# Rotary attention: scores of two heads in the two 64-row halves of the TensorE array, unpadded keys, maxima and subtractions of two score banks together

## The chip, the cores and the metric

The kernel runs on one core of one Trainium2 chip. The metric is the device time of one execution in microseconds (us), lower is better; it is the median of several runs. Engines: PE is TensorE, DVE is VectorE, ACT is ScalarE, POOL is GpSimd, and SP is SyncE, which issues the DMAs.

## The reference

There are 32 batches of 128 tokens with 256 features (x) and a context of the same shape. Two blocks follow one another. The first does a quantised self attention, a quantised cross attention and a gated feed-forward, each with a layer norm ahead and a residual. The second, in which the change lies, is a cross attention with rotary positions (16 heads of 64 features):

```python
q = rope((x @ Wq).reshape(B, S, 16, 64));  k = rope((context @ Wk).reshape(B, S, 16, 64))
v = (context @ Wv).reshape(B, S, 16, 64)
scores = einsum('bhqd,bhkd->bhqk', q / 8, k)
scores = where(mask[:, None, None, :], scores, -1e9)
out = einsum('bhqk,bhkd->bqhd', softmax(scores), v).reshape(B, S, 1024) @ Wo
y = layer_norm(x + out) * ln_gamma + ln_beta
```

All is float32. The mask in the inputs is all ones, but the kernel computes with whatever mask it is given.

## The kernel before, in words

`build` runs the stages one after the other, each over all 32 batches: self attention, cross attention, feed-forward (the first 927 us), a split of the weights of the last stage into high and low parts, and then `rotary_attention` (from 935 us to the end). The x of all batches stays on the chip.

`rotary_attention` is a software pipeline written out by hand. `pipeline` calls `step(t)` on each engine for t = -2 to 38; in step t the engine works on different batches: projections of batch t, turning of the roped q and k of batch t-1 (`S_TR`), scores, maxima, subtractions and exponentials of t-2 (`S_SC`), probabilities, attention times values and the output projection of t-3 (`S_AV`), residual and layer norm of t-4 and t-5. Within a step each engine runs its pieces strictly in the order in which the last lines of its `step` call them. Between engines there are only semaphores: a piece waits (`wait_ge`, `wait_from`) for counts that other pieces raise. So the order of the calls and the waits set everything.

The pieces of a step, with their engines:

- PE: `project_qk(0..3)` and `project_v(0..1)` (six products each, of high and low parts, into banks 1 to 3), `turn_bank("qk", 0..3)` (four transposes each of the roped q or k, into banks 6 and 7 in turn), `scores(0..3)` (banks 4 and 5), `turn_bank("p", 0..3)` (transposes of the probabilities), `turn_x` (next x), `turn_bank("o", 0..1)` (16 products of values and turned probabilities, alternately in the left and the right 64 columns of the array), and `project_output(0..1)`.
- DVE: `denominators` (sums of the exponentials and reciprocals), `rope(0..3)` (two products each with the cosine and sine tables), `row_max(0..3)`, `subtract(0..3)`, `residual`, `tables`, `mask_rows`, `copy_x`, `high_context`, `low_x`.
- POOL: `probabilities(0..3)`, `rope_sum(0..3)`, `low_context`, `last_steps` (end of the layer norm).
- ACT: copies of what PE has written (`turned_bank`, `values`, `high_x`) and `exponentials(0..1)`.

Scores before: a piece `scores(g)` does four heads into one bank. It first writes a mask row for each of the four heads: one product of a matrix of ones with `maskrow`, whose first three rows hold -1e9 in three bfloat16 parts where a key is masked (lines 1327 and 1328). On top it adds, for each head, q times k (line 1331). The turned q of two heads, 64 rows each, lies in one 128-row tile. So that one head's product doesn't see the other's rows, the keys are kept twice, in `kT[:, 0]` with the upper 64 rows zero and in `kT[:, 1]` with the lower ones zero; ACT makes the two copies with the scales `low` and `high` (lines 1232 and 1234). Each product uses all 128 rows. Each float32 product is two instructions in the profile (two weight loads and two MATMUL records), so one group has eight score records.

A group needs its bank read by the subtraction of two groups before (`wait_from(pe, sub_ready, 4 * b + g - 1)`), and DVE then takes its maximum and its subtraction before the next group's, with other pieces between. The mask bytes of a batch come by a small DMA of three rows in each step, and DVE turns them into `maskrow` (line 1031).

Of the kernel before, what the change touches and what calls it, by code (L numbers as in the profile page):

```python
# [5 lines left out]
ALU = mybir.AluOpType  # L6
# [835 lines left out]
def rotary_attention(nc, sh, wq, wk, wv, wo, ctx_dram, maskT_dram, maskrow_dram, neg_dram, out, weights_in):  # L842
# [9 lines left out]
    with stack:  # L852
# [4 lines left out]
        maskrow_u8 = [sb(f"maskrow_u8_{i}", [3, P], U8) for i in range(2)]  # L857
        mcol = sb("mcol", [P, B])
        neg3 = sb("neg3", [3, 1])
# [14 lines left out]
        kT = [sb(f"kT{i}", [P, 2, KE, P]) for i in range(2)]  # L874
# [23 lines left out]
        mask_row_in = [sem(f"mask_row_in{i}") for i in range(2)]  # L898
# [14 lines left out]
        k_odd = sem("k_odd")  # L913
# [51 lines left out]
        def _(sp):  # L965
            sp.dma_start(mask_u8[:, :], maskT_dram).then_inc(mask_in, 16)
            sp.dma_start(neg3[:, :], neg_dram).then_inc(mask_in, 16)

            def step(t, r):
# [5 lines left out]
                b = t  # L975
                if live(b):
                    wait_from(sp, mask_row_ready, b - 1)
                    sp.dma_start(maskrow_u8[r % 2][:, :], maskrow_dram[bass.ds(b * 3, 3), :]).then_inc(
                        mask_row_in[r % 2], 16)
# [11 lines left out]
        def _(dve):  # L991

            dve.memset(ones[:, :], 1.0).then_inc(setup, 1)
            for i in range(2):
                dve.memset(maskrow[i][:, :], 0.0).then_inc(setup, 1)
            dve.wait_ge(setup, 3)
            dve.wait_ge(mask_in, 32)
            dve.tensor_copy(mcol[:, :], mask_u8[:, :]).then_inc(setup, 1)
            dve.wait_ge(setup, 4)
            def step(t, r):  # L1000
# [23 lines left out]


                def mask_rows():
                    b, p = t - 1, (r - 1) % 2
                    if live(b):
                        dve.wait_ge(mask_row_in[p], pair_count(b, r - 1, p))
                        wait_from(dve, scores_done, 4 * (b - 1))  # L1030
                        dve.tensor_scalar(maskrow[p][0:3, :], maskrow_u8[p][:, :], 1.0, neg3[:, 0:1], ALU.subtract,
                                          ALU.mult).then_inc(mask_row_ready, 1)
# [41 lines left out]
                def row_max(g):  # L1074
                    b, p = t - S_SC, (r - S_SC) % 2
                    if live(b):
                        dve.wait_ge(scores_done, 4 * b + g + 1)
                        dve.tensor_reduce(mx[p][:, 4 * g:4 * g + 4],  # L1078
                                          bank_s[g % 2][:, :].rearrange("q (h k) -> q h k", h=4),
                                          AX.X, ALU.max).then_inc(max_ready, 1)  # L1080
# [33 lines left out]

                copy_x()
                denominators()
                rope(0)
                high_context()
                mask_rows()
                row_max(0)  # L1120
                tables()
                subtract(0)
                rope(1)
                row_max(1)
                subtract(1)
                residual()
                row_max(2)
                subtract(2)
                rope(2)
                row_max(3)  # L1130
                low_x()
                subtract(3)
# [5 lines left out]
        def _(pool):  # L1138
            def step(t, r):
# [51 lines left out]
                rope_sum(0)  # L1191
                probabilities(1)
                probabilities(2)
                rope_sum(1)
                low_context()
                probabilities(3)
                rope_sum(2)
                last_steps()
# [5 lines left out]
        def _(act):  # L1204
            low = cst[:, CONST["low"]:CONST["low"] + 1]
            high = cst[:, CONST["high"]:CONST["high"] + 1]

            def step(t, r):
                def values(n):
# [8 lines left out]
                def turned_bank(kind, i):  # L1218
# [4 lines left out]
                    if kind == "qk":  # L1223
                        b, p = t - S_TR, (r - S_TR) % 2
                        pieces = slice(i // 2 * 4, i // 2 * 4 + 4)
                        if i == 0:
                            wait_from(act, scores_done, 4 * (b - 1))
# [46 lines left out]
                turned_bank("o", 0)  # L1274
                values(1)
                exponentials(1)
# [5 lines left out]
        def _(pe):  # L1282
            pe.wait_ge(setup, 4)
# [3 lines left out]
            def step(t, r):  # L1287
# [29 lines left out]
                def scores(g):  # L1317
# [4 lines left out]
                    if g == 0:  # L1322
# [230 lines left out]
```

## Time and profile before

| | us |
|---|---|
| median of 3 runs | 1664.09 |
| lowest, highest | 1663.41, 1664.29 |
| profiled execution, its own time | 1663.97 |
| its span | 1662.2 |
| granted TensorE clock, mean of the span | 0.976 |

The times of single instructions in what follows come from that one profiled execution. The page of the profile gives busy times of each engine over the whole span and in 40 slices; a last-stage slice is any from the 24th on. Busy time isn't additive for PE: a MATMUL record lasts longer than its slot in the pipeline, so what a piece costs PE is the distance from its start to the next piece's start, which the chain of waits and the timeline show.

### The profile page before, as it was taken

The page shows a single profiled execution, that of the slowest core. Times are in us where ns is not written, and L with a number is a line of the kernel's source. Part 1 is how long each engine was busy: PE and PEld are TensorE (multiplying, and loading weights), DVE is VectorE, ACT ScalarE, POOL GpSimd, SP SyncE. Part 2 cuts the span into 40 slices and gives each one's busy share as a digit, 9 for nine tenths or more (in the row PEclk, how much of TensorE's full clock was granted, in tenths as well). Part 3 has the DMA queues.
Part 4 walks back from the last instruction along what each step waited for, and adds up shares of the span by engine and source line. Part 5 has one row for each costly group of instructions (what it writes and reads, how often), then busy time and mean ns, then how long its engine had stood idle before and what let it go on. Part 6 is the DMA issues. An engine that isn't in the chain of part 4 may idle for free. (4 is left out here: it accounts for less than half of the span.)

```text
span 1662.2 us, 37630 instructions
## 1 busy us (share of the span) xinstructions
PE 1580.3 (95%) x12800; PEld 1360.3 (82%) x12800; DVE 1220.5 (73%) x2092; ACT 1012.6 (61%) x1889; POOL 1015.4 (61%) x1108
## 2 busy tenths in 40 slices
PE   5999999689999997999999699999999999999997
PEld 4787777567777776999999688888888888888886
DVE  6999999489999966444444587777777777777764
ACT  4999999399999975434434244444444444444443
POOL 4888988478988973444444245555555555555554
PEclk8999999799999988999999899999999999999999
DMA  9000000000000000000000000000000000000000
GB/s 337 14 1 0 0 0 1 7 20 17 13 16 16 14 4 1 1 1 0 0 0 2 13 10 11 11 13 14 10 13 13 13 13 9 13 13 10 11 7 17
DMA packets 24178, 28.12 MB, mean 17 GB/s; under 512 B 2342, under 2 KB 22950, under 8 KB 23846
## 3 DMA queue, kind: packets, MB, share of 16 engines
q1 hardware_dynamic: 24102, 27.11, 5.0%
q8 instruction: 47, 0.77, 0.2%
q14 instruction: 29, 0.24, 0.0%
HBM read 22.91 MB, written 4.19 MB: 16 GB/s over the span
## 5 line engine op out<-in xcount | busy, mean ns | idle before, releaser
L1146 POOL TENSOR_TENSOR rot_roped<-rot_r 128x512 f32<-128x512 f32 x128 | 164.3, 1284 | 225.3 <-DVE rot_r L1069 225.3
L303 POOL TENSOR_TENSOR a_y<-a_e,a_rows 128x1024 f32<-128x1024 f32 x128 | 240.0, 1896 | 9.1 <-POOL a_rows L297 5.0
L1163 POOL TENSOR_TENSOR rot_e<-rot_e,rot_rows 128x512 f32<-128x512 f32 x128 | 131.6, 1040 | 97.2 <-DVE rot_rows L1042 97.2
L225 DVE TENSOR_REDUCE a_mx<-bank 128x4 f32<-128x512 f32 x256 | 163.4, 676 | 17.0 <-PE bank L502 16.5
L288 POOL TENSOR_TENSOR a_half<-a_e 128x512 f32<-128x512 f32 x128 | 163.2, 1293 | 20.2 <-ACT a_e L395 20.0
L513 PE MATMUL bank<-cst,a_y 128*128 128x128 f32 x1024 | 168.7, 290 | 3.6 <-POOL a_y L303 3.1
L235 DVE TENSOR_TENSOR a_e<-bank,a_mx 128x512 f32<-128x512 f32 x256 | 165.6, 668 | 0.0
L387 ACT ACTIVATE a_pT<-bank 128x512 uint8<-128x512 f32 x256 | 146.9, 604 | 18.7 <-PE bank L513 15.8
L513 PEld LDWEIGHTS bank<-cst,a_y 128*128 128x128 f32 x1024 | 115.9, 144 | 51.3 <-issue 41.2
L73 PE MATMUL bank<-ff_h_high,ff_w_high 128*128 128x256 f32 x512 | 146.6, 286 | 6.4 <-DVE ff_h_low L669 6.4
L395 ACT ACTIVATE a_e<-a_e,a_sc 128x1024 f32<-128x1024 f32 x128 | 147.9, 1156 | 3.3 <-DVE a_e L235 3.2
L754 ACT ACTIVATE ff_gl<-bank,col 128x256 f32<-128x256 f32 x128 | 60.4, 472 | 145.1 <-PE bank L73 145.1
L73 PE MATMUL bank<-ff_h_low,ff_w_high 128*128 128x256 f32 x512 | 146.3, 286 | 0.0
L73 PE MATMUL bank<-ff_h_high,ff_w_low 128*128 128x256 f32 x512 | 146.2, 286 | 0.0
L704 POOL TENSOR_TENSOR ff_g_low<-ff_gated,ff_g_high 128x256 fp32r<-128x256 f32 x128 | 93.4, 739 | 81.2 <-ACT ff_g_high L747 81.1
L1331 PEld LDWEIGHTS bank<-rot_kT,rot_qT 128*128 128x128 f32 x1024 | 134.5, 192 | 4.8
L1331 PE MATMUL bank<-rot_kT,rot_qT 128*128 128x128 f32 x1024 | 134.9, 275 | 0.0
L1078 DVE TENSOR_REDUCE rot_mx<-bank 128x4 f32<-128x512 f32 x128 | 87.2, 681 | 55.6 <-PE bank L1331 55.3
L1384 PE MATMUL bank<-Wo,rot_oT 128*128 128x256 f32 x512 | 122.0, 391 | 0.0
L656 DVE SCALAR_TENSOR_TENSOR ff_gated<-bank,col,ff_gl 128x256 f32<-128x256 f32 x128 | 60.6, 481 | 80.4 <-ACT ff_gl L754 76.2
L502 PE MATMUL bank<-a_ints 32*128 32x256 f16 x512 | 99.6, 278 | 16.6 <-DVE a_e L235 8.6
L1229 ACT ACTIVATE rot_qT<-bank 128x512 f32<-128x512 f32 x64 | 38.2, 598 | 124.8 <-PE bank L1346 124.8
(144 smaller groups left out, 4543.3 us busy)
## 6 DMA issues: line engine op xcount, KB each, us to landing
a_cT<-in_ctxT SPq DMA_DIRECT2D x32, 128.0 KB, 2.0
rot_cT<-in_ctxT SPq DMA_DIRECT2D x32, 128.0 KB, 2.0
out<-rot_fin SPq DMA_DIRECT2D x32, 128.0 KB, 1.7
xs<-in_x SPq DMA_DIRECT2D x1, 3200.0 KB, 17.1
ff_w<-in_ff_w SPq DMA_DIRECT2D x1, 2048.0 KB, 11.7
ff_w<-in_ff_w SPq DMA_DIRECT2D x1, 1024.0 KB, 13.9
Wq<-in_Wq SPq DMA_DIRECT2D x1, 1024.0 KB, 15.8
Wk<-in_Wk SPq DMA_DIRECT2D x1, 1024.0 KB, 11.2
```

The lines of the kernel that those rows point to most:

```text
L73: mm = pe.matmul(out, stationary[a], moving[b], start=start and i == 0, stop=stop and i == 2)
L225: dve.tensor_reduce(mx[p][:, 4 * g:4 * g + 4], bank_s[g % 2][:, :].rearrange("q (h k) -> q h k", h=4), AX.X, ALU.max).then_inc(max_ready, 1)
L235: dve.tensor_tensor(e[p][:, 4 * g:4 * g + 4, :], bank_s[g % 2][:, :].rearrange("q (h k) -> q h k", h=4), mx[p][:, 4 * g:4 * g + 4, None].t ...
L288: pool.tensor_tensor(half[:, hs, :], e[p][:, hs, 0:P // 2], e[p][:, hs, P // 2:P], ALU.add).then_inc(half_ready, 1)
L303: pool.tensor_tensor(y[p][:, hs, :], e[p][:, hs, :], rows[p][:, 2, hs, None].to_broadcast([P, 8, P]), ALU.mult).then_inc(y_ready, 1)
L387: act.activation(level[p][:, g * BANK:(g + 1) * BANK, 0], bank_t[g % 2][:, :], ACT.Copy).then_inc(pT_ready, 1)
L395: act.activation(es, es, ACT.Exp, scale=sc[:, 3:4]).then_inc(exp_ready, 1)
L513: mm = pe.transpose(bank_t[g % 2][:, n * P:(n + 1) * P], y[p][:, 4 * g + n, :], ident)
L1146: pool.tensor_tensor(roped[p][:, n % 2, half * BANK:(half + 1) * BANK], r1[n % 2][:, :], r2[n % 2][:, :], ALU.add).then_inc(rope_ready, 1)
L1163: pool.tensor_tensor(e[p][:, hs, :], e[p][:, hs, :], rows[p][:, 1, hs, None].to_broadcast([P, 4, P]), ALU.mult).then_inc(y_ready, 1)
L1331: mm = pe.matmul(bank_s[g % 2][:, n * P:(n + 1) * P], qT[p][:, h // 2, :], kT[p][:, h % 2, h // 2, :], start=False, stop=(n == 3))
L1384: mm = pe.matmul(bank_x[:, D:2 * D], oT[:, k, :], wo[:, k, :], start=(k == 0), stop=(k == KE - 1))
```

## The change

Mask and scores. `scores(n)` now does eight heads at once, into both banks. The rows are split: `rows[0]` is 0 to 63, `rows[1]` is 64 to 127. Two mask products (ones and maskrow of a half, 64 rows each) open the two banks, and then the heads alternate between the halves, even heads into bank 4, odd heads into bank 5. Turned keys are stored once, as they are; the copies with zeros, their second ACT operation and the semaphore `k_odd` go. The order of heads in `e` becomes even heads ahead of odd ones within each eight, and attention times values reads `pT` accordingly (`slot`). The mask row is now made by ACT, with one Identity activation of 128 rows with scale and bias from `neg`, out of mask bytes that are loaded once for all batches (512 KB, repeated over the 128 partitions) at the start of the stage; rows 0 to 2 and 64 to 66 get the three parts, the others zero. The small DMA in each step goes.

Orders. PE, DVE, POOL and ACT each get a new order of pieces. `project_v(0)` moves ahead of `project_qk(1)` and so gets its own wait for the low context part. `project_qk(3)` moves behind attention times values.

```diff
@@ rotary_attention, tiles and loads
-        maskrow_u8 = [sb(f"maskrow_u8_{i}", [3, P], U8) for i in range(2)]
+        maskall_u8 = sb("maskall_u8", [P, B * P], U8)
-        neg3 = sb("neg3", [3, 1])
+        neg = sb("neg", [P, 2])
-        kT = [sb(f"kT{i}", [P, 2, KE, P]) for i in range(2)]
+        kT = [sb(f"kT{i}", [P, KE, P]) for i in range(2)]
-            sp.dma_start(neg3[:, :], neg_dram).then_inc(mask_in, 16)
+            sp.dma_start(neg[:, :], neg_dram).then_inc(mask_in, 16)
+            sp.dma_start(maskall_u8[:, :], maskrow_dram).then_inc(mask_in, 16)
...
-                b = t
-                if live(b):
-                    wait_from(sp, mask_row_ready, b - 1)
-                    sp.dma_start(maskrow_u8[r % 2][:, :], maskrow_dram[bass.ds(b * 3, 3), :]).then_inc(
-                        mask_row_in[r % 2], 16)
@@ vector
-            for i in range(2):
-                dve.memset(maskrow[i][:, :], 0.0).then_inc(setup, 1)
-            dve.wait_ge(setup, 3)
-            dve.wait_ge(mask_in, 32)
+            dve.wait_ge(mask_in, 48)
...
-                def mask_rows():
-                    b, p = t - 1, (r - 1) % 2
-                    if live(b):
-                        dve.wait_ge(mask_row_in[p], pair_count(b, r - 1, p))
-                        wait_from(dve, scores_done, 4 * (b - 1))
-                        dve.tensor_scalar(maskrow[p][0:3, :], maskrow_u8[p][:, :], 1.0, neg3[:, 0:1], ALU.subtract,
-                                          ALU.mult).then_inc(mask_row_ready, 1)
@@ row_max
-                        dve.wait_ge(scores_done, 4 * b + g + 1)
+                        dve.wait_ge(scores_done, 2 * b + g // 2 + 1)
@@ order of DVE
+                denominators()
                 copy_x()
-                denominators()
+                tables()
+                row_max(0)
+                row_max(1)
+                subtract(0)
                 rope(0)
+                subtract(1)
+                rope(1)
                 high_context()
-                mask_rows()
-                row_max(0)
-                tables()
-                subtract(0)
-                rope(1)
-                row_max(1)
-                subtract(1)
                 residual()
                 row_max(2)
+                row_max(3)
                 subtract(2)
+                subtract(3)
                 rope(2)
-                row_max(3)
                 low_x()
-                subtract(3)
                 rope(3)
@@ order of POOL
                 probabilities(0)
-                rope_sum(0)
                 probabilities(1)
                 probabilities(2)
+                probabilities(3)
+                rope_sum(0)
                 rope_sum(1)
+                last_steps()
+                rope_sum(2)
                 low_context()
-                probabilities(3)
-                rope_sum(2)
-                last_steps()
                 rope_sum(3)
@@ scalar
+            act.wait_ge(mask_in, 48)
+                def mask_rows():
+                    b, p = t - 1, (r - 1) % 2
+                    if live(b):
+                        wait_from(act, scores_done, 2 * (b - 1))
+                        act.activation(maskrow[p][:, :], maskall_u8[:, bass.ds(b * P, P)], ACT.Identity,
+                                       bias=neg[:, 1:2], scale=neg[:, 0:1]).then_inc(mask_row_ready, 1)
...
-                        if i % 2 == 0:
-                            act.activation(qT[p][:, pieces, :].rearrange("c m t -> c (m t)"), bank[:, :],
-                                           ACT.Copy).then_inc(t_read, 1)
-                        else:
-                            act.activation(kT[p][:, 0, pieces, :].rearrange("c m t -> c (m t)"), bank[:, :],
-                                           ACT.Copy, scale=low).then_inc(k_odd, 1)
-                            act.activation(kT[p][:, 1, pieces, :].rearrange("c m t -> c (m t)"), bank[:, :],
-                                           ACT.Copy, scale=high).then_inc(t_read, 1)
+                        turned = (qT, kT)[i % 2][p]
+                        act.activation(turned[:, pieces, :].rearrange("c m t -> c (m t)"), bank[:, :],
+                                       ACT.Copy).then_inc(t_read, 1)
@@ order of ACT
+                mask_rows()
                 turned_bank("qk", 0)
                 turned_bank("qk", 1)
+                exponentials(0)
                 turned_bank("qk", 2)
                 turned_bank("qk", 3)
-                values(0)
                 turned_bank("p", 0)
                 turned_bank("p", 1)
-                exponentials(0)
+                values(0)
                 turned_bank("p", 2)
+                high_x()
                 turned_bank("p", 3)
-                high_x()
+                exponentials(1)
                 turned_bank("o", 0)
                 values(1)
-                exponentials(1)
                 turned_bank("o", 1)
@@ tensor, project_v
+                    pe.wait_ge(c_low, b + 1)
@@ tensor, scores
-                def scores(g):
+                def scores(n):
...
-                    wait_from(pe, sub_ready, 4 * b + g - 1)
-                    pe.matmul(bank_s[g % 2][:, :], ones[:, :],
-                              maskrow[p][:, None, :].to_broadcast([P, 4, P]), start=True, stop=False)
-                    for n in range(4):
-                        h = 4 * g + n
-                        mm = pe.matmul(bank_s[g % 2][:, n * P:(n + 1) * P], qT[p][:, h // 2, :],
-                                       kT[p][:, h % 2, h // 2, :], start=False, stop=(n == 3))
+                    wait_from(pe, sub_ready, 4 * b + 2 * n)
+                    rows = [slice(HW * u, HW * (u + 1)) for u in range(2)]
+                    for u in range(2):
+                        pe.matmul(bank_s[u][:, :], ones[rows[u], :],
+                                  maskrow[p][rows[u], None, :].to_broadcast([HW, 4, P]), start=True, stop=False)
+                    for i in range(4):
+                        for u in range(2):
+                            mm = pe.matmul(bank_s[u][:, i * P:(i + 1) * P], qT[p][rows[u], 4 * n + i, :],
+                                           kT[p][rows[u], 4 * n + i, :], start=False, stop=(i == 3))
                     mm.then_inc(scores_done, 1)
@@ tensor, turn_bank "o"
+                            slot = HB * i + h % 2 * 4 + j // 2
-                                           v[(r - S_AV) % 4][:, h * HW:(h + 1) * HW], pT[:, h, :],
+                                           v[(r - S_AV) % 4][:, h * HW:(h + 1) * HW], pT[:, slot, :],
@@ order of PE
+                scores(0)
                 turn_bank("qk", 0)
                 project_qk(0)
                 turn_bank("qk", 1)
-                scores(0)
+                turn_bank("qk", 2)
+                project_v(0)
                 project_qk(1)
-                turn_bank("qk", 2)
+                turn_bank("qk", 3)
                 scores(1)
-                turn_bank("qk", 3)
+                turn_bank("p", 0)
+                turn_bank("p", 1)
                 project_qk(2)
-                project_v(0)
-                turn_bank("p", 0)
-                scores(2)
-                turn_bank("p", 1)
+                turn_bank("p", 2)
                 turn_x()
-                project_qk(3)
-                turn_bank("p", 2)
                 turn_bank("p", 3)
-                scores(3)
                 project_v(1)
                 turn_bank("o", 0)
                 turn_bank("o", 1)
+                project_qk(3)
                 project_output(0)
                 project_output(1)
```

## Rows read from the trace of the kernel before

**Rows 1.** The page: busy times over the span.

```profile
PE 1580.3 (95%) x12800; PEld 1360.3 (82%) x12800; DVE 1220.5 (73%) x2092; ACT 1012.6 (61%) x1889; POOL 1015.4 (61%) x1108
```

**Rows 2.** Busy us per engine in one step: PE, PEld, DVE, ACT, POOL, clock, DMA.

```profile
1262.10:1284.20 22.10, 22.10 (x155) 19.05 (x154) 16.64 (x28) 10.23 (x17) 11.98 (x13) 1.00 0.03 12
```

**Rows 3.** Waits, 1000 to 1600 us: us in total, times, longest us.

```profile
PEld bank L1384 <- ACT rot_oT L1244: 11.0, 54, 0.3
```

**Rows 4.** The chain of waits in one step: start us, us, what.

```profile
1267.39 0.44 PE bank L1346 x4
1267.83 0.22 PE bank L1327
1268.04 0.89 PE bank L1331 x8
...
1277.69 1.39 PE bank L73 x6
1279.09 1.90 PE bank L1358 x32
```

**Rows 5.** Weight loads, by line (duration ns min/median/max), and one block's in the timeline.

```profile
L1331 PEld LDWEIGHTS bank<-rot_kT,rot_qT x1024: 190/192/200, 962.5 to 1636.9; 128*128 128x128 f32 x171
...
L1358 PEld LDWEIGHTS bank<-rot_pT,rot_v x1024: 132/137/137, 991.6 to 1650.1; 128*64 128x64 f32 x171
...
1648.52 1.75 PEld L1358 LDWEIGHTS bank<-rot_pT,rot_v 128*64 128x64 f32 x32 [0.99 <-ACT rot_pT L1239]
```

**Rows 6.** PE timeline around attention times values: start us, us, what.

```profile
1256.59 0.40 PE L73 MATMUL bank<-Wv_high,rot_cT_low 128*128 128x512 f32 x1
1256.92 1.97 PE L1358 MATMUL bank<-rot_pT,rot_v 128*64 128x128 f32 x32
1258.81 3.81 PE L1384 MATMUL bank<-Wo,rot_oT 128*128 128x256 f32 x16
```

**Rows 7.** PE timeline of the last steps.

```profile
1616.08 1.04 PE L1346 MATMUL bank<-cst,rot_roped 128*128 128x128 f32 x8
...
1644.11 0.63 PE L1351 MATMUL bank<-cst,rot_e 128*128 128x128 f32 x4 [0.92 <-POOL rot_e L1163]
```

**Rows 8.** DVE timeline, one step.

```profile
1260.22 2.29 DVE L1040 TENSOR_REDUCE rot_rows<-rot_e 128x16 f32<-128x2048 f32 x1 [1.57 <-ACT rot_e L1252]
...
1270.10 0.67 DVE L1078 TENSOR_REDUCE rot_mx<-bank 128x4 f32<-128x512 f32 x1
1270.81 0.69 DVE L1088 TENSOR_TENSOR rot_e<-bank,rot_mx 128x512 f32<-128x512 f32 x1
1271.41 0.42 DVE L1099 TENSOR_TENSOR rot_z<-bank,xs 128x256 f32<-128x256 f32 x1
...
1273.71 0.69 DVE L1078 TENSOR_REDUCE rot_mx<-bank 128x4 f32<-128x512 f32 x1 [0.16 <-PE bank L1331]
```

**Rows 9.** The mask operation on DVE, all of them (duration ns min/median/max).

```profile
L1031 DVE TENSOR_SCALAR rot_maskrow<-rot_maskrow_u,rot_neg x32: 189/1399/1406, 953.4 to 1616.2; 3x128 bf16<-3x128 uint8 x32
```

**Rows 10.** Timelines of ACT and POOL, one step.

```profile
1265.51 0.68 ACT L1234 ACTIVATE rot_kT<-bank,cst 128x512 f32<-128x512 f32 x1
...
1281.20 1.06 ACT L1252 ACTIVATE rot_e<-rot_e 128x1024 f32<-128x1024 f32 x1
...
1267.26 2.04 POOL L1163 TENSOR_TENSOR rot_e<-rot_e,rot_rows 128x512 f32<-128x512 f32 x2
```

**Rows 11.** ACT's groups by line, whole span: busy us, mean ns, idle before.

```profile
L414 ACT ACTIVATE a_hT<-bank,col 128x128 f32<-128x128 f32 x128 | 53.3, 484 | 13.4 <-PE bank L544 13.4
...
L414 ACT ACT_TABLE_LOAD x1 | 1.3, 1283 | 12.3 <-PE bank L544 12.3
```

**Rows 12.** DVE's first wait in the last stage, and DMA issues by size.

```profile
937.05 0.18 DVE L998 CAST rot_mcol<-rot_mask_u 128x32 f32<-128x32 uint8 x1 [1.29 <-DMA rot_neg<-in_neg]
...
rot_cT<-in_ctxT SPq DMA_DIRECT2D x32, 128.0 KB, 2.0
...
xs<-in_x SPq DMA_DIRECT2D x1, 512.0 KB, 8.1
```

More of the change, by code:

```diff
@@ L897, in rotary_attention @@
         xT_done = sem("xT_done")
-        mask_row_in = [sem(f"mask_row_in{i}") for i in range(2)]
         mask_row_ready = sem("mask_row_ready")
@@ L912, in rotary_attention @@
         t_read = sem("t_read")
-        k_odd = sem("k_odd")
         scores_done = sem("scores_done")
@@ L993, in _ @@
             dve.memset(ones[:, :], 1.0).then_inc(setup, 1)
-            for i in range(2):
-                dve.memset(maskrow[i][:, :], 0.0).then_inc(setup, 1)
-            dve.wait_ge(setup, 3)
-            dve.wait_ge(mask_in, 32)
+            dve.wait_ge(mask_in, 48)
             dve.tensor_copy(mcol[:, :], mask_u8[:, :]).then_inc(setup, 1)
-            dve.wait_ge(setup, 4)
+            dve.wait_ge(setup, 2)
             def step(t, r):
@@ L1204, in _ @@
         def _(act):
-            low = cst[:, CONST["low"]:CONST["low"] + 1]
-            high = cst[:, CONST["high"]:CONST["high"] + 1]
+            act.wait_ge(mask_in, 48)
             def step(t, r):
+                def mask_rows():
[4 more added lines that the diff above has]
+                                       bias=neg[:, 1:2], scale=neg[:, 0:1]).then_inc(mask_row_ready, 1)
                 def values(n):
@@ L1226, in turned_bank @@
                         if i == 0:
-                            wait_from(act, scores_done, 4 * (b - 1))
-                        if i % 2 == 0:
-                            act.activation(qT[p][:, pieces, :].rearrange("c m t -> c (m t)"), bank[:, :],
-                                           ACT.Copy).then_inc(t_read, 1)
-                        else:
-                            act.activation(kT[p][:, 0, pieces, :].rearrange("c m t -> c (m t)"), bank[:, :],
-                                           ACT.Copy, scale=low).then_inc(k_odd, 1)
-                            act.activation(kT[p][:, 1, pieces, :].rearrange("c m t -> c (m t)"), bank[:, :],
-                                           ACT.Copy, scale=high).then_inc(t_read, 1)
+                            wait_from(act, scores_done, 2 * (b - 1))
+                        turned = (qT, kT)[i % 2][p]
+                        act.activation(turned[:, pieces, :].rearrange("c m t -> c (m t)"), bank[:, :],
+                                       ACT.Copy).then_inc(t_read, 1)
                     elif kind == "p":
@@ L1282, in _ @@
         def _(pe):
-            pe.wait_ge(setup, 4)
+            pe.wait_ge(setup, 2)
             for s, n in weights_in:
@@ L1321, in scores @@
                         return
-                    if g == 0:
+                    if n == 0:
                         pe.wait_ge(t_read, filled(t - 1, QK[3]))
                         pe.wait_ge(mask_row_ready, b + 1)
-                    wait_from(pe, sub_ready, 4 * b + g - 1)
-                    pe.matmul(bank_s[g % 2][:, :], ones[:, :],
-                              maskrow[p][:, None, :].to_broadcast([P, 4, P]), start=True, stop=False)
-                    for n in range(4):
-                        h = 4 * g + n
-                        mm = pe.matmul(bank_s[g % 2][:, n * P:(n + 1) * P], qT[p][:, h // 2, :],
-                                       kT[p][:, h % 2, h // 2, :], start=False, stop=(n == 3))
+                    wait_from(pe, sub_ready, 4 * b + 2 * n)
[7 more added lines that the diff above has]
+                                           kT[p][rows[u], 4 * n + i, :], start=False, stop=(i == 3))
                     mm.then_inc(scores_done, 1)
@@ L1519, in layout @@
     consts[:, CONST["eps0"]], consts[:, CONST["eps1"]] = EPS0, EPS1
-    whole, neg = 10 ** 9, []
-    for _ in range(3):
+    whole, neg = 10 ** 9, np.zeros((P, 2), np.float32)
+    for i in range(3):
         unit = 1 << max(whole.bit_length() - 8, 0)
-        neg.append(whole // unit * unit)
-        whole -= neg[-1]
+        neg[i::HW, 0], neg[i::HW, 1] = whole // unit * unit, -(whole // unit * unit)
+        whole -= whole // unit * unit
     arrays = {
@@ L1529, in layout @@
         "maskT": g["mask_BxS2_bf1"].view(np.uint8).T,
-        "maskrow": np.repeat(g["mask_BxS2_bf1"].view(np.uint8), 3, axis=0),
-        "neg": np.array(neg, np.float32).reshape(3, 1),
+        "maskrow": np.broadcast_to(g["mask_BxS2_bf1"].view(np.uint8).reshape(1, B * P), (P, B * P)),
+        "neg": neg,
         "cols": np.concatenate(cols, axis=1), "rows": np.broadcast_to(np.concatenate(rows), (P, len(rows) * D)),
```

## The prediction

> **What bounds the kernel now.** I read the page first: TensorE (PE) is busy 95% of the span and no other engine more than 73% [rows 1]. The change lies in the last stage, so I next cut that stage into steps. One step, a batch's worth of work, is 22.10 us long, and PE is busy for all 22.10 of it at a granted clock of 1.00, the 2.4 GHz level; VectorE (DVE) is busy 16.64, ScalarE (ACT) 10.23, GpSimd (POOL) 11.98 [rows 2]. The list of waits says the same from the other side: PE waits for somebody only at the output projection, for the first oT copy, 11.0 us over 27 steps [rows 3]. So the stage goes at the pace of PE's own sequence, and a microsecond taken from that sequence is a microsecond per step until another engine or a wait takes over. The chain of waits gives each piece's share of the sequence [rows 4]: a bank of four turned pieces 0.44, a projection of six products 1.39, the whole attention-times-values block (32 records) 1.90, one score group 0.22 for its mask product and 0.89 for eight records; the output projection takes 3.81 with its wait [rows 6]. With 8 turned banks, 6 projections, two turned x pieces at 0.22, and 4 score groups: 3.52 + 8.34 + 0.22 + 1.90 + 3.81 + 4.42 = 22.2, the step. Scores and mask rows are 4 x (0.215 + 0.89) = 4.42 us of it, 20%.
>
> **What the change does on PE.** Before, a head's 64 key rows are padded with zeros to 128, so each score product uses all rows of the array, one after the other: eight records in 0.89, 0.111 each. Afterwards two heads sit in the two row halves and write two banks. The records stay as many (32 per step), so everything hangs on whether two neighbours run at once. No row of this trace shows two row halves at work; two rows bound it. The pessimistic end is the full-array pace, 0.111 per record, which gives nothing. The optimistic end is the nearest relative, the attention-times-values block, whose two heads go to two column halves: 32 records of the same 128 moving columns in 1.90, 0.059 each, that is 0.111 to 0.119 per pair [rows 4]. Its weight loads too lie side by side: 32 loads of 137 ns are 4.4 us one after another, and the load row shows them in 1.75; a full-width load lasts 192 [rows 5]. I take the column row, with 0.111 per pair, since shape, type and alternation of heads are the same.
> Each change between whole array and halves costs something. Around the column block: the last projection product starts at 1256.59, its slot is 0.23, the block starts at 1256.92, and the output projection at 1258.81 [rows 6]. From start to start that is 2.22; minus 0.23 and minus 16 pairs x 0.111 = 1.78 it leaves 0.21 for going in and out. The two bounds are 0.05 (part of the 0.21 is the wait for oT, at most 0.3 in [rows 3]) and 0.40. The new order has two score blocks a step where there were four groups: each is a pair of mask products (0.215, they too in two halves), 8 pairs (0.89) and 0.21, so 1.315; two are 2.63. The step loses 4.42 - 2.63 = 1.79 and becomes 20.31.
> The Trainium skill speaks against a full factor two. "TensorEngine Tiling (Array Packing)", Key Properties, says that changing the tiling mode drains the array; the 0.21 agrees. "TensorE: Matmul & The Clock Gate", Part 3, gives 3.07 times for four row tiles, that is 0.77 of the ideal; an estimate from that figure would make the scores 4.42 / 1.54 + 0.42 = 3.29 a step and the time about 1631. Its tiles had 512 columns, and the row of this kernel is closer, so the sum stays with the row; what half an overlap would do is a rival below.
>
> **Which steps gain.** Batches 0 to 31 have their scores in steps 2 to 33. Steps 2 to 31 have all their projections and are bound by PE: 30 x 1.79 = 53.7. The two last have none. There step 32 starts at 1616.08 and the last batch's first probabilities are turned at 1644.11, 28.0 later [rows 7]. Without projections PE must wait in the new order, because the second score block needs both subtractions of the first, behind the 2.29 us denominators. By my walk the 28.0 becomes about 27: 1 us of gain, between -2 and +4.
>
> **The walk of one step** (what hides the rest). PE, with times from the start of a step: scores 1.3, qk bank 1.75, projection 3.1, two banks 4.0, v 5.4, projection 6.8, bank 7.2, scores 8.6, two banks 9.4, projection 10.8, bank, x, bank 11.9, v 13.3, attention times values 15.2, projection 16.6, output 20.3. DVE: its operations follow each other at 0.60 to 0.71 (maximum, subtraction, next), the denominators take 2.29 [rows 8]. The longest loop: last projection 16.6, its two products 17.9, denominators and reciprocal 20.5 (0.15 of the next step), x copy and tables, two maxima (the scores are there at 1.4), subtraction, two rotary products, second subtraction: 5.2. PE wants the banks at 7.2, so 2 us are spare. The copy and tables now stand right behind the denominators, where POOL starts its four probabilities of 1.04 each [rows 10]. The mask operation on DVE shows what that neighbourhood does: 189 ns at its shortest, 1399 in the median [rows 9]. One such wait (1.2) is covered by the 2 us, two are not quite. Second half: rotary products after 6.8 until 8.1, context copy, residual block 2.3 (1271.41 to 1273.71) [rows 8], 10.7; two maxima and two subtractions, 13.3; PE wants them at 20.3. The exponentials (1.06) then end at 14.4 [rows 10] and the two oT copies after them by 16.8; the output projection now has a qk projection ahead of it and asks at 16.6 for the first only. POOL: probabilities until 4.4, then the sums as DVE delivers; the last ends near 19.2, and PE wants it at 6.8 of the next step.
> DVE's sum: 16.64 minus the mask operation 1.4, so about 15.3, with port waits at most 18. ACT: the four key copies of 0.69 become two plain ones, minus about 1.6; the mask row moves here at about 0.5 (a 128x128 Identity with operands from memory takes 484 ns in an earlier stage, [rows 11]); 9.2 in all. Identity adds no table load: that earlier stage has one table load for 128 Identity activations [rows 11], with Exp activations between them in the code. POOL keeps all its work. SP issues one DMA fewer per step; those transfers were made a step ahead, and no wait of [rows 3]'s view is for them. The new wait of the v projection on the low context is met: POOL makes that in the step before, and behind it PE has the same wait anyway.
> The price at the start: DVE and ACT now wait for a 512 KB load instead of two tiny ones, and SP's context loads queue behind it. Before, DVE waited for the tiny one 1.29 [rows 12]. A 512 KB load took 8.1 us in a crowded queue, a 128 KB one 2.0 [rows 12]; bounds 0.5 and 7, nearest the second one with four times the bytes in an empty queue, so I take +2.
>
> **The sum.** 1663.97 (the profiled execution; span 1662.2 and 1.8 around it; the median of three runs is 1664.09) - 53.7 - 1 + 2 = 1611.3.
>
> **Rivals.**
> Forecast, row halves run in pairs and PE stays the bound: 1611, chance 0.70. Its own range: switches of 0.05 to 0.40 a block move it by -10 and +11, the start and the end by a few; 1600 to 1625.
> Slower: the halves take turns. All 32 records go at 0.111 and the four mask products at 0.215, and the switches come on top: 2 x (0.43 + 1.78 + 0.21) = 4.84 a step, +0.42, times 30 is +13, plus 2 at the start: 1678. It decides from a pair that takes more than 0.218. For it: both records of a product (high and low part) share one half, so that neighbours in program order are not always of different halves. Against it: the column block has the same order and runs in pairs. Chance 0.10.
> Weight loads take turns, products do not: a load of 128 columns lasts 192 ns against 137 for 64 columns [rows 5], 55 per 64 columns, so 0.11 a load and 0.22 a pair: 2 x (0.215 + 1.76 + 0.21) = 4.37, a gain of 0.05 a step, 1664: no change. The column rows would hardly show it, since two 64-column loads in turn also fit in 0.11; but their durations overlap. Chance 0.05.
> The halves overlap in part: a pair takes 0.17, midway between the column block's 0.119 and two full loads in turn, 0.222. Then 2 x (0.215 + 1.36 + 0.21) = 3.57, a gain of 0.85 a step, 25.5: 1639. For it: the two halves here share the output partitions, which the column halves do not; against it: they write two banks. The page cited above points this way. Chance 0.08.
> A new wait takes half of the gain: pairs as forecast, but DVE behind POOL loses the 2 us of slack, or the third p copy holds up the attention block (slack 0.3 by the walk). Two port waits too many cost about 0.9 a step, 27 us: 1638. For it: the 1.40 of [rows 9]; against it: only two DVE operations stand in that place. Chance 0.07.
> Range 1597 to 1642: the first case and most of the last two. A measurement here can tell about 0.2% (3.3 us) from no change. Faster 0.84, within it 0.06, slower 0.10.
>
> **What would show it.** Pairs: the score records of a block in 0.9 to 1.0 us for 16, starting in twos, and a step of 20.3. The halves in turn: 1.8 for 16 and a step of 22.5. Switches: the gap from the last record to the next bank. The new wait: idle time of PE in front of the second score block (released by DVE's subtraction) or of the attention block (by ACT's copy); none means the walk holds. DVE's tables at 1.1 or more a piece would confirm the port. The start: DVE's first copy later by 2. I am wrong if the step is above 21 without PE idling, since then pairs don't run like the column block.

## The result, and the profile after

The changed kernel takes 1614.08 us (median of 4 runs, 1613.96 to 1614.83) against 1664.16 before: a ratio of 0.9701, 95% interval 0.9684 to 0.9718, 50.1 us less. Forecast were 1611.3 and 52.7 less.

The page of the profile after, first line and busy times, to be read beside [rows 1]:

```profile
span 1612.3 us, 37506 instructions
...
PE 1525.7 (95%) x12800; PEld 1295.2 (80%) x12800; DVE 1173.6 (73%) x2058; ACT 980.4 (61%) x1857; POOL 1017.6 (63%) x1108
```

PE has the same number of instructions and the same share of the span: its busy time and the span shrank together. The busy table of one step (PE, PEld, DVE, ACT, POOL, clock, DMA share, GB/s), beside [rows 2]:

```profile
1261.08:1281.39 20.31, 20.31 (x157) 17.01 (x158) 15.22 (x27) 9.18 (x16) 12.01 (x13) 1.00 0.04 13
```

The chain of waits over that step (start us, us, what) beside [rows 4]:

```profile
1261.08 0.32 PE bank L1313 x2
1261.40 0.89 PE bank L1317 x16
1262.30 0.58 PE bank L1332 x4
1262.88 1.38 PE bank L73 x6
...
1267.90 0.44 PE bank L1332 x4
1268.34 0.32 PE bank L1313 x2
1268.66 0.89 PE bank L1317 x16
...
1274.44 1.90 PE bank L1345 x32
1276.34 1.60 PE bank L73 x6
1277.94 3.45 PE bank L1371 x16
1281.39 0.32 PE bank L1313 x2
```

L1313 is the mask product, L1317 the score product. Sixteen score records now stand in the 0.89 us in which [rows 4] had eight. A step runs from 1261.08 to 1281.39, 20.31 us, and PE is the whole chain. What surrounds the 0.89: a mask pair takes 0.32, where one full-array product took 0.22, and the turned bank behind the block takes 0.58 instead of 0.44. So entering the row halves costs 0.10 and leaving them about 0.15 in this sequence.

The timeline after, start of one block (start us, us, engine, line, operation), cut to 0.4 us:

```profile
1268.27 0.42 PEld L1317 LDWEIGHTS bank<-rot_kT,rot_qT 64*128 64x128 f32 x4
...
1268.50 0.27 PE L1317 MATMUL bank<-rot_kT,rot_qT 64*128 64x128 f32 x2
```

Two MATMUL records stand in the 0.27 us that one lasts, and four weight loads in 0.42. All loads of that line last 188 ns in the median, as long as full-height ones (192 in [rows 5]):

```profile
L1317 PEld LDWEIGHTS bank<-rot_kT,rot_qT x1024: 187/188/334, 961.7 to 1585.3; 64*128 64x128 f32 x171
```

Both products and loads run in pairs, then; a load of 64 rows isn't shorter, it has company. What shows the pairs is their rate, not that loads overlap: full-height loads overlap too, since eight of 192 ns [rows 5] fit into a group of 0.89 us [rows 4].

Where the 49.9 us between the two spans (1662.2 and 1612.3) came from, cut at starts of PE pieces in the timelines:

| stretch | before | after | difference | forecast |
|---|---|---|---|---|
| stages ahead, to the last stage's first DMA issue | 935.34 | 933.55 | -1.8 | 0 |
| from there to step 2 | 24.9 | 28.2 | +3.3 | +2 |
| steps 2 to 31 | 655.9 | 603.8 | -52.1 | -53.7 |
| step 32 to the end | 46.1 | 46.8 | +0.7 | -1 |

The first line is the same code in both; in the experiments below that issue came between 932.7 and 935.6, and at 935.56 in a second profile of the changed kernel, so it is scatter between profiles.

### The profile page after: what moved, and what is told of

It is laid out like the page before. It is cut to its first block and busy times, and to the rows that moved or that the text cites. A ratio compares the mean times of both kernels' runs of the same rounds, so it can differ in the third digit from the quotient of the medians.

```text
span 1612.3 us, 37506 instructions
## 1 busy us (share of the span) xinstructions
PE 1525.7 (95%) x12800; PEld 1295.2 (80%) x12800; DVE 1173.6 (73%) x2058; ACT 980.4 (61%) x1857; POOL 1017.6 (63%) x1108
## 5 line engine op out<-in xcount | busy, mean ns | idle before, releaser
L1048 DVE TENSOR_TENSOR rot_r<-bank,rot_tabk 128x512 f32<-128x512 f32 x64 | 44.3, 692 | 147.6 <-PE bank L73 147.6
L1371 PE MATMUL bank<-Wo,rot_oT 128*128 128x256 f32 x512 | 116.0, 380 | 0.0
L1221 ACT ACTIVATE rot_pT<-bank 128x512 f32<-128x512 f32 x128 | 73.0, 599 | 61.2 <-PE bank L1337 61.2
L1371 PEld LDWEIGHTS bank<-Wo,rot_oT 128*128 128x128 f32 x512 | 96.9, 190 | 14.6 <-ACT rot_oT L1226 0.5
```

The lines of the kernel that those rows point to most:

```text
L1371: mm = pe.matmul(bank_x[:, D:2 * D], oT[:, k, :], wo[:, k, :], start=(k == 0), stop=(k == KE - 1))
```

## The experiments

Each run is compared with the kernel before in the same job, that is, in a group of runs on one chip. From job to job one and the same kernel differs by about 2 us: the kernel before took 1661.8, 1663.3, 1664.1 and 1664.2, the changed one 1614.1 and 1616.0. A difference of that size to 1614 says nothing by itself; there the rows of a step decide.

**Do the pairs come by themselves?** Only the order of the heads of a block differs:

```diff
-                    for i in range(4):
-                        for u in range(2):
+                    for u in range(2):
+                        for i in range(4):
```

> The changed kernel, but a score block does the four heads of the lower row half first and then the four of the upper half, instead of alternating. Theory: two records run at once only where neighbours in program order belong to different halves. Then the 16 records of a block go at 0.111 us each, 1.78 instead of 0.89, a step grows from 20.31 to about 22.1, and the time from 1614 to about 1614 + 32 x 1.78 = 1671 (1665 to 1675). Rival: PE looks far enough ahead to find the other half's records by itself; then the order doesn't matter and it stays at 1614.

Measured: 1649.7 us, between the two. Chain of waits, one block:

```profile
1256.02 0.32 PE bank L1313 x2
1256.34 1.44 PE bank L1317 x16
1257.78 0.59 PE bank L1332 x4
```

1.44 us are 13 slots of 0.111: three pairs and ten single records. Both theories fall. The order matters, yet PE does reach over to the other half: in the trace the first two loads side by side stand at the block's fifth record (1256.62), where I take the second to be the upper half's first load, four places ahead of its turn. That load takes until the next slot, so its product counts as a pair with the sixth record, three places ahead. Two blocks a step at +0.55 and 32 steps make 35, the difference measured against 1614.

**How far it looks.** The order lower, lower, upper, upper, twice, in runs of four records:

```diff
-                    for i in range(4):
-                        for u in range(2):
+                    for i, u in ((0, 0), (1, 0), (0, 1), (1, 1), (2, 0), (3, 0), (2, 1), (3, 1)):
```

> The changed kernel with the heads of a block in the order lower, lower, upper, upper, twice over. The run with four heads in turn had a block of 1.44 instead of 0.89 (16 in single file would be 1.78): the upper half's first load started beside the lower's fifth record of eight, so PE looks about four records ahead. Theory (look-ahead of four records): with runs of four records the first slot is single and then most are pairs; 9 to 10 slots of 0.111 instead of 8, a block of 1.0 to 1.1, time 1621 to 1628. Rival (only direct neighbours pair; the three overlaps seen came from something else): about 13 slots, 1.44, time 1649.

Measured: 1621.1 us. Chain of waits:

```profile
1245.14 0.32 PE bank L1313 x2
1245.46 1.00 PE bank L1316 x16
```

Nine slots instead of eight. Here the second load of the block already has company, again four places ahead, and its product pairs three places ahead. That gives 9 slots here and 13 above, as measured; pairs four places ahead would give 8 and 12, and pairs of direct neighbours alone would give about 13 here. So one look-ahead explains both runs. It also answers what spoke for the slower rival, that the two records of a product share one half: two in a row are well inside what PE looks over.

**What does the partner cost?** The odd heads' score products are left out (both mask products stay):

```diff
-                        for u in range(2):
-                            mm = pe.matmul(bank_s[u][:, i * P:(i + 1) * P], qT[p][rows[u], 4 * n + i, :],
-                                           kT[p][rows[u], 4 * n + i, :], start=False, stop=(i == 3))
+                        mm = pe.matmul(bank_s[0][:, i * P:(i + 1) * P], qT[p][rows[0], 4 * n + i, :],
+                                       kT[p][rows[0], 4 * n + i, :], start=False, stop=(i == 3))
```

> The changed kernel without the scores of the odd heads: only the mask products and the lower half's eight records are left in a block. Theory: the partner in the other half is free, so leaving it out changes nothing: 8 records at 0.109 to 0.111 us, 0.89 a block, 1614 (1612 to 1616). Rival: a record without a partner is quicker, because weight loads or the output of two halves share something; then a block gets shorter, and with records at 0.08 the time would be 1614 - 64 x 0.25 = 1598.

Measured: 1616.6 us. Chain of waits:

```profile
1260.37 0.32 PE bank L1313 x2
1260.70 0.89 PE bank L1316 x8
```

Eight records take what sixteen take, and the step is 20.31 (1240.06 to 1260.37) as in the changed kernel. The time lies 0.6 above the range expected, but not in these steps: steps 2 to 31 take 603.8 in both, and 2.0 us more stand behind step 32, for a reason that no run shows. In a full block the second half is free, and a half without partner is no quicker than a full array: a record's 0.111 doesn't hang on its rows.

**The order alone.** Keys padded and all products over 128 rows, one bank after the other, in the new order of all engines. ACT makes two copies of the keys again, and the mask bytes loaded at the start are those of four batches, 64 KB instead of 512. Of the edit, the products:

```diff
-                        pe.matmul(bank_s[u][:, :], ones[rows[u], :],
-                                  maskrow[p][rows[u], None, :].to_broadcast([HW, 4, P]), start=True, stop=False)
-                    for i in range(4):
-                        for u in range(2):
-                            mm = pe.matmul(bank_s[u][:, i * P:(i + 1) * P], qT[p][rows[u], 4 * n + i, :],
-                                           kT[p][rows[u], 4 * n + i, :], start=False, stop=(i == 3))
+                        pe.matmul(bank_s[u][:, :], ones[:, :],
+                                  maskrow[p][:, None, :].to_broadcast([P, 4, P]), start=True, stop=False)
+                    for u in range(2):
+                        for i in range(4):
+                            mm = pe.matmul(bank_s[u][:, i * P:(i + 1) * P], qT[p][:, 4 * n + i, :],
+                                           kT[p][:, u, 4 * n + i, :], start=False, stop=(i == 3))
```

> The new orders of all engines, two banks at a time, but keys padded as before and every mask and score product over all 128 rows, bank after bank. (Mask bytes of four batches are used again for all, 64 KB instead of 512.) Theory: the gain is that of the row halves, and the order gives only the wait for the first oT copy back. PE: 22.10 - 0.16 = 21.94 a step, so 1614 + 30 x 1.63 = 1663, minus about 2 for the smaller load: 1661 (1656 to 1668). Rival: the new order alone gives a large part, by removing waits that the profile puts down to busy time: 1640 or less. A third: ACT with its double key copies no longer fits the new order and PE waits for it: above 1670.

Measured: 1666.5 us, with 1661.8 for the kernel before in the same job (ratio 1.0023, interval 1.0013 to 1.0032). Chain of waits:

```profile
1241.51 0.43 PE bank L1321 x2
1241.95 1.78 PE bank L1325 x16
1243.73 0.44 PE bank L1340 x4
...
1263.55 0.43 PE bank L1321 x2
```

The step is 22.04 against 22.10. The turned bank behind the block is back at 0.44: without the mode there is no exit to pay. So the order by itself gives about 1.6 us in steps 2 to 31 (654.3 against 655.9), and the first and last steps take more than that back: the start is 1.1 us longer (26.0 against 24.9), and from step 32 to the end it is 50.7 against 46.1. The gain in the steady steps is the row halves'. The order still is needed: sixteen records at once write both banks.

**The price of a change of mode.** Each block cut in two, with the next turned bank in between:

```diff
-                scores(0)
+                scores(0, 0)
                 turn_bank("qk", 0)
+                scores(0, 1)
```

> The changed kernel with each score block cut in two, four pairs each, with the next turned bank (whole array) between the parts: four blocks of half-array work a step instead of two, same work. Theory: each block pays 0.25 us for the change of mode, 0.10 ahead and 0.15 behind; two more are 0.5 a step and 16 in all: 1630 (1626 to 1634). Rival: the 0.10 and 0.15 belong to the mask products and to the weight load behind a wait, not to the mode; then it stays within 3 us of 1614.

Measured: 1639.4 us. Chain of waits:

```profile
1240.89 0.32 PE bank L1314 x2
1241.22 0.44 PE bank L1318 x8
1241.66 0.59 PE bank L1339 x4
1242.25 0.65 PE bank L1318 x8
1242.89 0.59 PE bank L1339 x4
```

The mechanism holds, the size was too small. Leaving costs 0.15 each time. Entering costs 0.21 (0.65 against 0.44) where a float32 score product comes first, against 0.10 where a bfloat16 mask product does; the loads of the two last 188 and 93 ns in the trace, so a longer first load standing bare is the likely reason, not one that a run has isolated. Two more blocks are 0.75 a step (1240.89 to 1261.95 is 21.06), 24 in all. The Trainium skill, "TensorEngine Tiling (Array Packing)", Key Properties, has the array drained at each change of mode; these rows agree in that each change has a price, in and out.

**How much room has DVE?** One more reduction behind the denominators, of 1024 and of 3072 columns:

```diff
                 denominators()
+                if live(t - S_SC):
+                    dve.tensor_reduce(spare[:, r % 2, :], xs[:, 0:1024 or 0:3072], AX.X, ALU.max)
                 copy_x()
```

> The changed kernel with one more reduction of 1024 columns (about 1.15 us) on DVE behind the denominators of each step; its output is used by nobody. Theory (PE is the bound and DVE has 2.0 us to spare ahead of the second score block): the step stays at 20.31 and the time within 0.2% of 1614. Rival (the step is only accidentally as long as PE's sum, DVE's loop is as tight): plus 1.15 a step, 1614 + 37 = 1651.

> The same with 3072 columns (about 3.4 us). Theory: 2.0 us are absorbed, the remaining 1.4 come out as idle time of PE in front of the second score block; step 21.7, time 1614 + 31 x 1.4 = 1657. Rival (the slack is larger, since the denominators could start earlier or the walk misses something): 1614 to 1630. Rival (none absorbed): 1614 + 31 x 3.4 = 1719.

Measured: 1618.1 and 1671.4 us. The changed kernel's DVE timeline shows the room: the second subtraction starts at 1265.60 and lasts 0.68, and PE begins the second block at 1268.27, 2.0 later.

```profile
1261.51 1.12 DVE L1033 TENSOR_SCALAR rot_tabk<-cst,rot_mcol 128x128 f32<-128x128 f32 x1
...
1265.60 0.68 DVE L1070 TENSOR_TENSOR rot_e<-bank,rot_mx 128x512 f32<-128x512 f32 x1
1267.94 0.69 DVE L1048 TENSOR_TENSOR rot_r<-bank,rot_tabk 128x512 f32<-128x512 f32 x1 [1.66 <-PE bank L73]
```

With 1.16 us more, the step is 20.38 (DVE's last rotary product at 1242.56 and 1262.94), so nearly all of it is absorbed. The time lies 0.8 above the range expected (within 0.2% of 1614): against the profile of the changed kernel, steps 2 to 31 are 4.7 us longer, 2.6 of them in step 3, where PE waits for DVE anyway, and under 0.1 in each of the others. With 3.29 more, the waits (us in total, times, longest, 1000 to 1550 us) have

```profile
PEld bank L1317 <- DVE rot_e L1071: 34.7, 25, 1.4
```

1.4 a time, the size expected. But the step grew by 1.7, and the time by 57 (54 between the two profiles), not 43. The chain goes on from ACT's exponentials to its copy of a turned q and only then to PE's probabilities:

```profile
1252.67 0.68 DVE rot_e L1071
1253.38 0.04 ACT rot_e L1238
...
1254.34 0.59 ACT rot_qT L1220
1254.93 0.04 issue
1254.97 1.14 PE bank L1341 x8
```

The delayed subtractions hold the exponentials, those hold the copies queued behind them on ACT, and PE waits a second time, for the bank, 0.3 each time (8.1 us in 25 waits). Step 3 alone grew by 5.1. My expectation had followed the first wait only.

**The start.** The 512 KB of mask bytes loaded behind the first contexts, with a semaphore of their own:

```diff
-            sp.dma_start(maskall_u8[:, :], maskrow_dram).then_inc(mask_in, 16)
...
+                if isinstance(t, int) and t == -1:
+                    sp.dma_start(maskall_u8[:, :], maskrow_dram).then_inc(mask_all_in, 16)
...
-            dve.wait_ge(mask_in, 48)
+            dve.wait_ge(mask_in, 32)
...
-            act.wait_ge(mask_in, 48)
+            act.wait_ge(mask_in, 32)
...
+                        if isinstance(t, int) and t == 1:
+                            act.wait_ge(mask_all_in, 16)
```

> The changed kernel with the 512 KB load of mask bytes moved behind the first two context loads, with its own semaphore, for which ACT waits only in step 1, ahead of the first mask row. Theory: the 3.80 us between its issue and DVE's first operation is paid by the whole stage, against 1.22 for the tiny loads before; the first PE instruction comes about 3 us sooner and the time is 1611 (1610 to 1612). Rival: the load then delays the contexts or the fill is bound by something else, and it stays at 1614.

Measured: 1612.5 us, in another job than the changed kernel. In the chains after, and then here, the load and what is behind it:

```profile
934.41 3.80 DMA rot_maskall_u<-in_maskrow
...
938.89 0.68 PE bank L1358 x2
```

```profile
935.04 0.34 SPq L965
...
935.43 1.78 DMA rot_neg<-in_neg
...
937.89 0.67 PE bank L1362 x2
```

PE's first instruction comes 5.34 us after the stage's first DMA issue (933.55) in the changed kernel, 2.37 before the change and 2.85 here. 2.5 us are gone ahead of PE's first instruction. The 1.5 between two medians of different jobs can't confirm that by itself. The profiles do: from that first DMA issue to the end it is 678.8 and 678.7 us in the two profiles of the changed kernel and 675.6 here.

**Fewer changes of mode.** From the prices above: let column halves and row halves follow each other, by taking a step's first score block back into the step before.

```diff
-                scores(0)
                 turn_bank("qk", 0)
...
                 turn_bank("o", 1)
+                scores(0)
                 project_qk(3)
```

(`scores(0)` then works on batch t + 1 - S_SC.) It ran in one job with the changed kernel and with both edits together.

> The changed kernel itself, as the yardstick on the chip of the two runs beside it: 1614 (1612 to 1616).

> The changed kernel with the first score block of a step moved back to the end of the step before, right behind attention times values, ahead of the last qk projection; nothing else. Column halves and row halves then follow each other. Theory: each change of mode costs, at the rows of after, 0.21 out of the values, 0.10 into and 0.15 out of the scores; the first two become one change (0.10) and the last comes ahead of a projection (0.21): 0.46 become 0.31, 0.15 a step, 4.5 in all, 1609.5. Rival: going from column to row halves costs as much as out and in: no change, 1614. Rival: DVE's subtraction of the last group isn't done by then (by the trace it is, 3 us ahead) and PE waits: slower.

> Both: the score block beside the values, and the mask bytes loaded behind the first contexts. Theory: the two gains add, 4.5 of the order and 2.5 of the start (the first PE instruction came 2.5 us earlier after the stage's first DMA issue in the run with the late load): 1607. Rival: the order gives nothing, 1611.5.

| kernel, same job | median us | ratio to before, 95% interval |
|---|---|---|
| before | 1664.12 | |
| changed | 1615.98 | 0.9710 (0.9697 to 0.9723) |
| score block beside the values | 1611.34 | 0.9684 (0.9670 to 0.9697) |
| the same and late mask load | 1607.75 | 0.9662 (0.9647 to 0.9676) |

Chain of waits with the score block beside the values:

```profile
1256.65 1.90 PE bank L1346 x32
1258.55 0.32 PE bank L1314 x2
1258.87 0.89 PE bank L1318 x16
1259.76 1.60 PE bank L73 x6
1261.36 1.73 PE bank L1372 x8
```

The output projection begins at 1241.19 and at 1261.36, so a step is 20.17, 0.14 less than 20.31, where 0.15 were worked out. Entering row halves from column halves costs the same 0.10 as from the whole array; the gain is that one exit (0.21 ahead of a projection) serves both. 4.6 us were measured for it, where 4.5 were worked out, and 3.6 more for the late load, where 2.5 were; from the first DMA issue to the end the late load is worth 3.0 here and 3.2 above. The last kernel is the fastest: 56.4 us under the kernel before.

## Why the prediction was right, point by point

The gain came by the mechanism forecast, pairs of row halves with PE as the bound. That the time came within 2.8 us is in part luck: steps 2 to 31 gained 1.6 us less than forecast, the start cost 1.3 more and the end 1.7 more, and 1.8 of scatter in the stages ahead went the other way.

- *PE's sequence sets the step.* Held: the chain of a steady step has no other engine, and 20.31 was forecast and is measured.
- *Pairs of row halves run at the column block's pace.* Held: 0.89 for sixteen records. The slower rival, the rival of loads in turn and that of a partial overlap are out by this row and by the run with one half. Of the arguments for it only the rate of the column block carried; that its loads lie side by side [rows 5] said little, since full-height loads overlap as well. The bound of 0.218 a pair for the slower rival doesn't come out of its own terms: a step of 22.10 is reached at 0.223 with the mask products in pairs. The figure of the Trainium skill that I had weighed ("TensorE: Matmul & The Clock Gate", Part 3, 3.07 times for four row tiles) would have given less than these runs show.
- *Mode changes at 0.21 a block.* Mis-sized: 0.25 here (0.10 in, 0.15 out), so a block is 1.36 and not 1.315, 0.09 a step more.
- *Nothing from the wait for oT.* Mis-sized the other way: the output projection fell from 3.81 [rows 6] to 3.45, and the projection now behind the values grew by 0.21 to 1.60, 0.15 less in sum. With small differences elsewhere these two terms cancel; that the step is exact to 0.01 is partly luck.
- *All of steps 2 to 31 gain 1.79.* Off by one step. Step 3 gained nothing (22.12 before, 22.18 after, from first piece to first piece), because in it PE waits once for DVE, which comes out of the filling pipeline late. The timeline after:

```profile
983.49 0.39 PE L1313 MATMUL bank<-rot_maskrow,rot_ones 64*128 64x512 bf16 x2 [1.40 <-DVE rot_e L1070]
```

- *The start, +2.* Mis-sized: +3.3, of which 3.0 stand ahead of PE's first instruction. The 512 KB load held DVE's first copy until 3.80 after its issue. My range for it was 0.5 to 7, and I leaned to the small end.
- *The last steps, -1.* The wrong sign: +0.7. The wait that I had named is there, 2.59 in step 33 for the subtraction. [rows 7] looks at the last batch's first probabilities; in the new order these are turned at 1595.09, 29.6 after the start of step 32, against 28.0 before and 27 forecast. But this isn't what ends last. The chain that does goes from the last exponentials over the denominators to POOL's probabilities, and the denominators start 25.0 after the start of step 32 instead of 24.2. The wait in the timeline after, and then the start of the denominators in the chains of waits, after and before:

```profile
1583.64 0.61 PE L1313 MATMUL bank<-rot_maskrow,rot_ones 64*128 64x512 bf16 x2 [2.59 <-DVE rot_e L1070]
```

```profile
1590.47 2.30 DVE rot_rows L1022
```

```profile
1640.27 2.30 DVE rot_rows L1040
```

- *DVE has 2 us to spare, and loses one at the tables.* Held: 2.0 by the timeline, the tables take 1.12 beside POOL (0.27 in the run with 3.29 us more, where they come later), and 1.16 us more were absorbed but for 0.07 a step. The rival of a new wait had the right place: it is where the long DVE run broke.
- *ACT's mask row at 0.5, and no table load.* Held: 503 ns in the mean, three table loads in the whole execution before and after, and the step's ACT time is 9.18, where 9.2 was forecast:

```profile
L1193 ACT ACTIVATE rot_maskrow<-rot_maskall_u,rot_neg 128x128 bf16<-128x128 uint8 x7 | 3.5, 503 | 0.0
```

Of the 49.9 between the two spans 1.8 are scatter of the stages ahead; in the later job with both kernels the difference of the medians was 48.1.

## What to carry to other kernels

Where a product contracts over only 64 rows, don't pad it: put two of them into the two row halves, alternate them in program order and give them two banks. Here that gave twice the rate, at 0.1 to 0.2 us in and 0.15 to 0.2 out for each block. Make the blocks long and lay blocks of half-array work next to each other, for one exit then served both. If PE is the bound, add up its sequence from the chain of waits before and after, and check by the clock of one step how much room the next engine keeps; look at the first and last steps by themselves, since there the order that fits the steady step makes PE wait.

## What the runs showed of the hardware that was not expected

- PE takes up the other row half's work ahead of its turn, but not far: 0.89, 1.00 and 1.44 us for the same sixteen records in runs of two, four and eight. The traces of two runs have the load four records ahead and the product paired three ahead, and that gives both times; what sets it is open.
- A weight load and a product over 64 rows take as long as over 128 (188 and 192 ns a load, 0.111 us a record), with or without a partner (sixteen or eight records in 0.89 us).
- Going from column halves to row halves costs no more than coming from the whole array, 0.10 us ahead of a bfloat16 product. From the whole array ahead of a float32 product it was 0.21.
